# Two key blocks a step in the last attention chunk, and row-sum logarithms spread by transposing a repeated column

## The chip, the cores and the metric

The kernel runs as one program on one core of a Trainium2 chip. The metric is device time in microseconds of one execution, the median of several runs. A core has a matrix engine (TensorE, PE in the profile, with its weight loads as PEld), three elementwise engines (VectorE as DVE, ScalarE as ACT, GpSimd as POOL), a queue engine for transfers (SyncE, SP), an on-chip memory of 128 partitions (SBUF) and eight accumulator banks of 512 f32 columns (PSUM) that the matrix engine writes.

## What is computed

A graph layer followed by a transformer layer, both residual, on 3327 rows of 128 features (padded to 26 blocks of 128). Cut to what matters here:

```python
# graph layer: three attention heads over a dense adjacency
att = where(edge_adj > 0, e_plus[None, :], NEG_INF)
att = where(edge_adj < 0, e_minus[None, :], att)
head = (softmax(att, axis=1) * edge_adj) @ hW          # summed over 3 heads
# transformer layer: causal attention, 4 query heads on 2 key/value heads, head size 32
scores = where(causal, einsum("bhtd,bhsd->bhts", q, k) / sqrt(32), -1e30)
y = einsum("bhts,bhsd->bhtd", softmax(scores, axis=-1), v)
x = x + y @ wo.T
# then a router that gives each row two of eight expert networks
```

For the graph layer the kernel needs, for every row and head, the logarithm of the softmax's denominator, and it needs minus that logarithm along the free dimension, the same in all 128 partitions (the tile NM, 3 heads by 3328 columns), because the weights are computed transposed.

## The kernel before

The program is a sequence of blocks that all engines leave and enter together: normalisation, sparse products of the graph, row sums by bands (`bands_program`), the heads' products (`merged_program`), gated units, the queries, keys and values (`qkv_program`), attention (`attention_program`) and the experts (`experts_program`). Within a block each engine has its own instruction list, written out in order, and semaphores set who waits for whom. There is no scheduler.

**Row sums by bands (lines 405 to 551).** The 26 blocks go in two parts (`HALVES`, 16 and 10 blocks). TensorE sums masked exponentials into PSUM banks 0 to 6 (line 542). For each part VectorE (`shifts`, lines 477 to 508) reduces the sums, finds the largest band, lets ScalarE take one Exp and one Ln (lines 528, 531), and writes NL, minus the logarithm, as a column per block and head. To turn these columns into rows that stand in all partitions, VectorE multiplies the identity by three columns of a block (`diagonals`, line 473, into one of two buffers `b_dg`), TensorE multiplies a matrix of ones by that (line 550, 384 columns, into one of two banks), and ScalarE copies the bank into NM (`spread_out`, line 521). This happens 26 times. The first part's blocks are handed out inside the second part's `shifts`, eight before the wait for Exp and eight before the wait for Ln (`SPARE`); the last ten follow it. When line 542 has ended, SyncE loads the first two adjacency slabs of the next block (line 447).

**The next block** begins with the load of `m_wg` (line 574), and VectorE's first instruction there reads NM (line 586).

**Attention (lines 1363 to 1712).** Queries go in seven chunks, six of four blocks (512 columns) and a last one of two (256 columns). `attention_plan` writes the steps of a chunk: one for each diagonal block, and then one for each earlier key block, 24 for the last chunk. A step on TensorE is `scores` (four f32 matmuls, one a head, and four bf16 matmuls that subtract the row maximum, lines 1519 and 1525), the tasks of that step, then `values` and `sums` of the step before (lines 1543, 1550). ScalarE takes one Exp of all four heads a step (line 1589). There is one set of four PSUM banks for the scores, so `scores` of a step waits for the Exp of the step before:

```python
if n:
    pe.wait_ge(s_e, n)
```

In the last chunk the tasks on TensorE are few: the row maxima of that chunk were found in the chunk before, and behind its third step stands the output projection of the chunk before (`("proj", c)` at `first[c + 1] + 2`, line 1508), which waits for VectorE's divisions. GpSimd writes 40 scatters of routed rows meanwhile (line 1735), and the experts' first load (line 1882) waits for them and for the end of the attention block.

Of the kernel before, what the change touches and what calls it, by code (L numbers as in the profile page):

```python
# [5 lines left out]
P = 128  # L6
N = 3327
NB = (N + P - 1) // P
NP = NB * P
C = 128  # L10
HEADS = 3
# [14 lines left out]
HALVES = [(0, 16), (16, 10)]  # L26
# [387 lines left out]
def bands_program(nc, t, T, MASK, ahead):  # L414
# [15 lines left out]
    with ExitStack() as ctx:  # L430
        sem = lambda name: T["sem"]("s_" + name)
        dg = ctx.enter_context(nc.sbuf_tensor("b_dg", [P, 2, HEADS, P], F32))
        ps = ctx.enter_context(nc.psum_tensor("b_ps", [P, 8, BANK], F32))
        s_dve, s_z, s_exp, s_u, s_sum, s_ln, s_lin, s_diag, s_bc, s_bank = map(
            sem, ("dve", "z", "exp", "u", "sum", "ln", "lin", "diag", "bc", "bank"))
# [4 lines left out]
        PAIRS = [7, 0]  # L440
        SPARE = [[range(0)] * 2, [range(0, 8), range(8, 16)]]
# [8 lines left out]
        def _(v):  # L450
# [18 lines left out]
            def diagonals(blocks):  # L469
                for q in blocks:  # L470
                    if q >= 2:
                        v.wait_ge(s_bc, q - 1)
                    v.tensor_tensor(dg[:, q % 2], T["eye"][:].unsqueeze(1).to_broadcast([P, HEADS, P]),
                                    NL[:, HEADS * q:HEADS * (q + 1)].unsqueeze(2).to_broadcast([P, HEADS, P]),
                                    ALU.mult).then_inc(s_diag, 1)

            def shifts(g, spare):
# [32 lines left out]
            shifts(0, SPARE[0])  # L510
            shifts(1, SPARE[1])
            diagonals(range(16, NB))

        @block.scalar
        def _(a):
            a.wait_ge(s_z, 1)
            a.activation(value, value, ACT.Exp).then_inc(s_exp, 1)
            def spread_out(blocks):
                for q in blocks:
                    a.wait_ge(s_bc, q + 1)  # L520
                    a.copy(NM[:, :, q * P:(q + 1) * P], ps[:, PAIRS[q % 2], 0:HEADS * P].rearrange(
                        "p (h i) -> p h i", h=HEADS)).then_inc(s_bank, 1)
# [12 lines left out]
        @block.tensor  # L535
        def _(pe):
# [9 lines left out]
            for q in range(NB):  # L546
                pe.wait_ge(s_diag, q + 1)
                if q >= 2:
# [817 lines left out]
def attention_plan():  # L1366
# [6 lines left out]
    for c, (q0, nb) in enumerate(QCH):  # L1373
        steps += [(c, q0 + i, i) for i in range(nb)] + [(c, kb, None) for kb in range(q0)]
# [23 lines left out]
def attention_program(nc, t, T, E):  # L1398
# [14 lines left out]
    with ExitStack() as ctx:  # L1413
# [44 lines left out]
        def _(pe):  # L1458
# [53 lines left out]
            def scores(n):  # L1512
                c, kb, i = steps[n]
                q0, col, w = QCH[c][0] * P, 0 if i is None else i * P, width[c]
                if n:
                    pe.wait_ge(s_e, n)
                for h in range(AH):
                    r = slice(HD * h, HD * (h + 1))
                    pe.matmul(S[:, h, col:w], K32[r, kb * P:(kb + 1) * P], Q32[r, q0 + col:q0 + w],  # L1519
                              start=True, stop=False, tile_position=(HD * h, 0))  # L1520
                if n == first[c]:
                    pe.wait_ge(s_mr, number["row", c] + 1)
                for h in range(AH):
                    r = slice(HD * h, HD * (h + 1))
                    m = pe.matmul(S[:, h, col:w], two[r, :], NR[r, c % 2, col:w],  # L1525
                                  start=False, stop=i is None, tile_position=(HD * h, 0))
                if i is not None:
                    for h in range(AH):
                        for r in range(0, P, HD):
                            m = pe.matmul(S[r:r + HD, h, col:col + P], T["eyeb"][:, r:r + HD], T["cmaskT"][:],  # L1530
                                          start=False, stop=True, tile_position=(0, r))
                m.then_inc(s_s, 1)

            def values(n):
                c, kb, i = steps[n]
# [4 lines left out]
                for h in range(AH):  # L1540
                    r = slice(HD * h, HD * (h + 1))
                    g = HD * (h // REP)
                    pe.matmul(O[r, col:w], V[:, kb, g:g + HD], pt[:, n % 2, h, col:w],  # L1543
                              start=n == first[c], stop=False, skip_group_check=True, tile_position=(0, HD * h))

            def sums(n):
                c, kb, i = steps[n]
                col, w = 0 if i is None else i * P, width[c]
                for h in range(AH):
                    m = pe.matmul(D[HD * h:HD * (h + 1), col:w], T["ones"][:, 0:HD], pt[:, n % 2, h, col:w],  # L1550
                                  start=n == first[c], stop=False, skip_group_check=True, tile_position=(0, HD * h))
# [22 lines left out]
        def _(a):  # L1574
# [9 lines left out]
            for n, (c, kb, i) in enumerate(steps):  # L1584
                col, w = 0 if i is None else i * P, width[c]
# [18 lines left out]
        def _(v):  # L1604
# [69 lines left out]
            for n, (c, kb, i) in enumerate(steps):  # L1674
# [622 lines left out]
```

## Time and profile before

| what | value |
|---|---|
| time, median of three runs (lowest to highest) | 1616.7 us (1615.26 to 1622.78) |
| the profiled execution: its own time, and the span of its trace | 1617.27 us, 1615.5 us |
| TensorE busy | 1432.0 us, 89% of the span |
| VectorE, ScalarE, GpSimd busy | 1073.3, 664.4, 100.9 us |
| second part of the row sums, from the last line-542 matmul to the next block's first instruction | 289.4 to 319.0 us |
| last chunk of attention, from its fourth step to the copy of its sums | 1363.7 to 1409.5 us |

The span is the time from the first to the last traced instruction; the 1.8 us between it and the execution's own time lie around it. A busy time is a sum over the span; an engine that is busy may still not be what the end waits for, so the stages that a change touches are read by themselves, in order of time.

### The profile page before, as it was taken

Reading aid. Unit: us, or ns where it says so; the run is one execution under the profiler, and the core shown is the slowest. Engines: PE = TensorE matmul, PEld = TensorE weight load, DVE = VectorE, ACT = ScalarE, POOL = GpSimd, SP = SyncE. Lnnn points to the kernel's source line nnn. Section 1 sums busy time; section 2 is a strip of 40 time slices with the busy share of each in tenths; the row PEclk is TensorE's granted clock in tenths of the full one; section 3 lists DMA queues with packets and bytes.
Section 4 is the critical chain, followed back from the end, with each engine's and each line's share of the span. In section 5 each row is a group of like instructions: output and inputs, shape, how many; then the busy total and the mean of one; then the engine's idle time right before and its main releaser. Section 6 shows DMA issues by size and latency. Waiting matters only on the chain. (4 is left out here: it accounts for less than half of the span.)

```text
span 1615.5 us, 23307 instructions
## 1 busy us (share of the span) xinstructions
PE 1432.0 (89%) x9630; PEld 713.1 (44%) x9630; DVE 1073.3 (66%) x1525; ACT 664.4 (41%) x599; POOL 100.9 (6%) x109
## 2 busy tenths in 40 slices
PE   4898996789999999999895787899989999889992
PEld 4343446334444444444343343333333333467772
DVE  5565643688888888888277868768686765035653
ACT  3000000487767767767255221333434444433330
POOL 0000000000000000000000000000000003500256
PEclk9899997989999999999897859999999999989996
DMA  4576730232232232220100235000000001111233
GB/s 162 186 257 198 251 118 2 109 149 85 85 127 84 85 125 87 85 85 0 45 0 27 100 75 178 2 2 1 2 2 2 2 1 59 44 53 53 71 87 101
DMA packets 58586, 128.67 MB, mean 80 GB/s; under 512 B 6853, under 2 KB 43757, under 8 KB 54765
## 3 DMA queue, kind: packets, MB, share of 16 engines
q1 hardware_dynamic: 55149, 120.31, 22.5%
q0 software_dynamic: 3328, 6.82, 1.4%
q8 instruction: 79, 1.29, 0.3%
q14 instruction: 30, 0.25, 0.0%
HBM read 109.52 MB, written 13.76 MB: 76 GB/s over the span
## 5 line engine op out<-in xcount | busy, mean ns | idle before, releaser
L650 PE MATMUL m_G<-room,m_hw 128*128 128x512 f32 (+1 forms) x1092 | 442.5, 565 | 6.5 <-DVE room L592 6.5
L650 PEld LDWEIGHTS m_G<-room,m_hw 128*128 128x128 f32 x1092 | 208.5, 191 | 242.5 <-issue 225.7
L1632 DVE TENSOR_REDUCE t_pm<-t_M 128x1 f32<-128x512 f32 (+3 forms) x392 | 232.9, 631 | 101.1 <-PE t_M L1472 64.5
L1589 ACT ACTIVATE t_pt<-t_S 128x2048 f32<-128x2048 f32 (+1 forms) x110 | 168.6, 1532 | 278.8 <-PE t_S L1525 181.1
L1472 PE MATMUL t_M<-KA,QA 96*32 96x512 bf16 (+3 forms) x1568 | 140.7, 382 | 28.3 <-DVE t_pm L1632 23.4
L313 PE MATMUL a_ps<-a_at,H 128*128 128x512 f32 (+1 forms) x364 | 158.1, 587 | 0.0
L592 DVE TENSOR_TENSOR room<-room 128x3328 f32<-128x3328 f32 x42 | 150.8, 3619 | 7.0 <-ACT room L620 4.4
L586 DVE TENSOR_SCALAR room<-NM,Ecol 128x3328 f32<-128x3328 f32 x52 | 101.6, 1953 | 65.9 <-PE m_G L650 64.1
L1472 PEld LDWEIGHTS t_M<-KA,QA 96*32 96x32 bf16 x1568 | 39.1, 96 | 168.1 <-DVE t_pm L1632 144.0
L1519 PE MATMUL t_S<-Q,K 32*128 32x512 f32 (+3 forms) x880 | 109.0, 565 | 3.8 <-ACT t_pt L1589 1.2
L622 ACT ACTIVATE room<-room 128x3328 f32<-128x3328 f32 x26 | 77.4, 2976 | 80.6 <-DVE room L586 80.6
L313 PEld LDWEIGHTS a_ps<-a_at,H 128*128 128x128 f32 x364 | 69.5, 197 | 83.9 <-issue 83.2
L1543 PE MATMUL t_O<-t_pt,V 128*32 128x512 f32 (+3 forms) x880 | 98.7, 524 | 0.6 <-ACT t_rec L1582 0.5
L1550 PE MATMUL t_D<-t_pt,ones 128*32 128x512 f32 (+3 forms) x880 | 97.5, 518 | 0.0
L625 ACT ACTIVATE room<-NM,EcolN 128x3328 f32<-128x3328 f32 x26 | 80.0, 3077 | 15.2 <-PE m_G L650 15.2
L620 ACT ACTIVATE room<-room 128x3328 f32<-128x3328 f32 x26 | 77.4, 2977 | 20.5 <-DVE room L586 20.5
L306 ACT COPY NS<-a_ps 128x1792 f32<-128x1792 f32 (+1 forms) x2 | 3.1, 1546 | 199.4 <-PEq L370 199.4
L1735 POOL DMA_INDIRECT xtable<-R,x_slot x52 | 50.1, 964 | 533.7 <-DVE x_slot L1829 518.4
L628 ACT ACTIVATE room<-room 128x3328 f32<-128x3328 f32 x26 | 77.4, 2978 | 0.8
L260 DVE TENSOR_SCALAR room<-a_at 128x1792 fp8e4<-128x1792 f32 (+1 forms) x52 | 53.4, 1026 | 36.0 <-DMA a_at<-in_adjT 35.1
L1938 DVE TENSOR_TENSOR e_hh<-e_sg,e_ps 128x341 f32<-128x341 f32 x66 | 33.7, 510 | 60.7 <-ACT e_sg L2005 51.4
L2005 ACT ACTIVATE e_sg<-e_ps 128x341 f32<-128x341 f32 x66 | 30.1, 457 | 90.0 <-PE e_ps L2075 90.0
(291 smaller groups left out, 1770.1 us busy)
## 6 DMA issues: line engine op xcount, KB each, us to landing
a_at<-in_adjT SPq DMA_DIRECT2D x26, 896.0 KB, 4.8
room<-in_adjT SPq DMA_DIRECT2D x14, 1664.0 KB, 6.7
a_at<-in_adjT SPq DMA_DIRECT2D x26, 768.0 KB, 4.3
XR<-in_adjT SPq DMA_DIRECT2D x6, 1664.0 KB, 7.0
H<-in_adjT SPq DMA_DIRECT2D x6, 1664.0 KB, 7.1
e_xt<-xtable SPq DMA_DIRECT2D x15, 256.0 KB, 3.1
ytable<-e_y SPq DMA_DIRECT2D x15, 256.0 KB, 2.4
q_cs<-in_rope SPq DMA_DIRECT2D x1, 3328.0 KB, 10.8
```

The costliest lines, as they stand in the source:

```text
L313: m = pe.matmul(ps[:, a:a + w], H[:, b.row, :], at[:, b.slot, a:a + w], start=b.start, stop=False, skip_group_check=True)
L586: v.tensor_scalar(ys[n % NY], NM[:, h, :], Ecol[:, b * EROWS + h:b * EROWS + h + 1], 0.0, ALU.add, ALU.min).then_inc(s_z, 1)
L592: v.tensor_tensor(ys[n % NY], ys[n % NY], slots[b % NA], ALU.mult).then_inc(s_w, 1)
L620: a.activation(ys[n % NY], ys[n % NY], ACT.Exp).then_inc(s_y, 1)
L625: a.activation(ys[(n + 2) % NY], NM[:, 2, :], ACT.Relu, scale=-1.0, bias=EcolN[:, b * EROWS + 2:b * EROWS + 3]).then_inc(s_relu, 1)
L650: m = pe.matmul(G[:, k, 0:w], hw[:, b % 2, h * C:(h + 1) * C], ys[n % NY][:, c0:c0 + w], start=(n == 0), stop=(n == HEADS * NB - 1), skip_ ...
L1472: m = pe.matmul(bank[r:r + HD, 0:w], QA[0:STACK, h, q + r:q + r + HD], KA[0:STACK, h // REP, kc * BANK:kc * BANK + w], start=True, stop=no ...
L1519: pe.matmul(S[:, h, col:w], K32[r, kb * P:(kb + 1) * P], Q32[r, q0 + col:q0 + w], start=True, stop=False, tile_position=(HD * h, 0))
L1543: pe.matmul(O[r, col:w], V[:, kb, g:g + HD], pt[:, n % 2, h, col:w], start=n == first[c], stop=False, skip_group_check=True, tile_position ...
L1550: m = pe.matmul(D[HD * h:HD * (h + 1), col:w], T["ones"][:, 0:HD], pt[:, n % 2, h, col:w], start=n == first[c], stop=False, skip_group_che ...
L1589: a.activation(pt[:, n % 2, :, col:w], S[:, :, col:w], ACT.Exp, scale=float(HD) ** -0.5).then_inc(s_e, 1)
L1632: v.tensor_reduce(pm[:, kc, h, s:s + 1], bank[:, 0:w], AX, ALU.max).then_inc(s_mr, 1)
```

## The change

Two separate edits.

**Row sums.** The identity products, their buffer `dg` and the list `SPARE` go. TensorE transposes a single column of NL that is read 128 times (a stride of nought), which gives a bank whose 128 partitions all hold that column as a row. One unit of work q is up to four blocks of one head (512 columns): twelve units for the first part, nine for the second (six of four blocks, three of two), 78 transpositions. Five banks are used in a ring. Each part's units wait for that part's NL alone (`s_nl`). ScalarE copies the twelve first units and every other one after, VectorE the other four. On ScalarE six copies stand ahead of the second part's Exp and three ahead of its Ln.

**Attention.** A step of the last chunk takes two key blocks side by side in the same banks (2 by 256 columns): eight score matmuls of 256 columns, four subtractions of 512 columns that read the 256 row maxima twice, one Exp of 512 columns a head, eight `values` and eight `sums`. The last chunk has 14 steps in place of 26. Other chunks keep one block a step.

```diff
-        PAIRS = [7, 0]
-        SPARE = [[range(0)] * 2, [range(0, 8), range(8, 16)]]
+        RINGED = [7, 0, 1, 2, 3]
+        spread = [(b, min(4, first + nb - b), h) for first, nb in HALVES for b in range(first, first + nb, 4)
+                  for h in range(HEADS)]
+        early = sum(1 for b, _, _ in spread if b < HALVES[0][1])
+        by_act = [q < early or q % 2 == 0 for q in range(len(spread))]
+
+        def given(engine, q, copy, s_own):
+
+            b, nb, h = spread[q]
+            engine.wait_ge(s_bc, q + 1)
+            copy(NM[:, h, b * P:(b + nb) * P], ps[:, RINGED[q % 5], 0:nb * P]).then_inc(s_own, 1)
...
-            def diagonals(blocks):
...
-                diagonals(spare[0])
                 v.wait_ge(s_ln, 2 * g + 1)
...
-                diagonals(spare[1])
                 v.wait_ge(s_ln, 2 * g + 2)
                 step(v.tensor_tensor(Lg, sg, tg, ALU.add))
-                step(v.tensor_scalar(NLg, Lg, -1.0, None, ALU.mult))
+                v.tensor_scalar(NLg, Lg, -1.0, None, ALU.mult).then_inc(s_nl, 1)
...
-            diagonals(range(16, NB))
+            for q in range(early, len(spread)):
+                if not by_act[q]:
+                    given(v, q, v.tensor_copy, s_vec)
+            v.wait_ge(s_nl, 2)
...
+                if g:
+                    for q in range(0, early // 2):
+                        given(a, q, a.copy, s_act)
                 a.wait_ge(s_lin, 2 * g + 1)
                 a.activation(y, y, ACT.Exp).then_inc(s_ln, 1)
-                spread_out(SPARE[g][0])
+                if g:
+                    for q in range(early // 2, 3 * early // 4):
+                        given(a, q, a.copy, s_act)
                 a.wait_ge(s_lin, 2 * g + 2)
                 a.activation(sg, sg, ACT.Ln).then_inc(s_ln, 1)
-                spread_out(SPARE[g][1])
-            spread_out(range(16, NB))
+            for q in range(3 * early // 4, len(spread)):
+                if by_act[q]:
+                    given(a, q, a.copy, s_act)
...
-            for q in range(NB):
-                pe.wait_ge(s_diag, q + 1)
-                if q >= 2:
-                    pe.wait_ge(s_bank, q - 1)
-                pe.matmul(ps[:, PAIRS[q % 2], 0:HEADS * P], T["ones"][:],
-                          dg[:, q % 2].rearrange("p h i -> p (h i)"), start=True, stop=True).then_inc(s_bc, 1)
+            for q, (b, nb, h) in enumerate(spread):
+                if q in (0, early):
+                    pe.wait_ge(s_nl, 1 if q == 0 else 2)
+                if q >= 5:
+                    used = sum(by_act[0:q - 4])
+                    if by_act[q - 5]:
+                        pe.wait_ge(s_act, used)
+                    else:
+                        pe.wait_ge(s_vec, q - 4 - used)
+                for i in range(nb):
+                    n = HEADS * (b + i) + h
+                    m = pe.transpose(ps[:, RINGED[q % 5], i * P:(i + 1) * P], NL[:, n:n + 1].to_broadcast([P, P]),
+                                     T["eye"][:])
+                m.then_inc(s_bc, 1)
...
-        steps += [(c, q0 + i, i) for i in range(nb)] + [(c, kb, None) for kb in range(q0)]
+        each = 4 // nb
+        steps += [(c, [q0 + i], i) for i in range(nb)] + [(c, [kb + j for j in range(each)], None)
+                                                          for kb in range(0, q0, each)]
...
+                for j, kb in enumerate(blocks):
+                    for h in range(AH):
+                        r = slice(HD * h, HD * (h + 1))
+                        pe.matmul(S[:, h, j * w + col:(j + 1) * w], K32[r, kb * P:(kb + 1) * P],
+                                  Q32[r, q0 + col:q0 + w], start=j == 0, stop=False, skip_group_check=True,
+                                  tile_position=(HD * h, 0))
...
+                    rows = NR[r, c % 2, col:w].unsqueeze(1).to_broadcast([HD, count, w - col])
+                    m = pe.matmul(S[:, h, col:col + count * (w - col)].rearrange("p (j q) -> p j q", j=count),
+                                  two[r, :], rows, start=False, stop=i is None, skip_group_check=True,
+                                  tile_position=(HD * h, 0))
...
-            for n, (c, kb, i) in enumerate(steps):
-                col, w = 0 if i is None else i * P, width[c]
+            for n, (c, blocks, i) in enumerate(steps):
+                col, w = 0 if i is None else i * P, len(blocks) * width[c]
```

`values` and `sums` loop over the step's blocks in the same way.

ScalarE's list in the row sums, from the first part's Exp to the end of the block (H and rowed hold the bands and the column results, b_ps is the PSUM tile). Before:

```order
L528 ACTIVATE H<-H 128x576
L531 ACT_TABLE_LOAD
L531 ACTIVATE rowed<-rowed 128x48
L528 ACT_TABLE_LOAD
L528 ACTIVATE H<-H 128x360
L521 COPY NM<-b_ps 128x3x128 x8
L531 ACT_TABLE_LOAD
L531 ACTIVATE rowed<-rowed 128x30
L521 COPY NM<-b_ps 128x3x128 x18
```

And now:

```order
L526 ACTIVATE H<-H 128x576
L531 ACT_TABLE_LOAD
L531 ACTIVATE rowed<-rowed 128x48
L449 COPY NM<-b_ps 128x512 x6
L526 ACT_TABLE_LOAD
L526 ACTIVATE H<-H 128x360
L449 COPY NM<-b_ps 128x512 x3
L531 ACT_TABLE_LOAD
L531 ACTIVATE rowed<-rowed 128x30
L449 COPY NM<-b_ps 128x512 x6
L449 COPY NM<-b_ps 128x256 x2
```

Six copies now stand ahead of the table load and Exp of the second part, three in place of eight ahead of its Ln, and eight in place of eighteen behind it.

TensorE's list in the last chunk, from the projection of the chunk before on (t_S are the scores, t_NR the subtracted maxima, t_O and t_D the weighted values and the sums). Before, and so on for 23 steps:

```order
L1508 MATMUL t_M<-t_wo,t_os 128x128 x4
L1519 MATMUL t_S<-Q,K 128x256 x4
L1525 MATMUL t_S<-t_NR,two 128x256 x4
L1543 MATMUL t_O<-t_pt,V 32x256 x4
L1550 MATMUL t_D<-t_pt,ones 32x256 x4
```

And now, and so on for 11 steps:

```order
L1519 MATMUL t_M<-t_wo,t_os 128x128 x4
L1532 MATMUL t_S<-Q,K 128x256 x8
L1540 MATMUL t_S<-t_NR,two 128x512 x4
L1560 MATMUL t_O<-t_pt,V 32x256 x8
L1568 MATMUL t_D<-t_pt,ones 32x256 x8
```

A step holds twice the score, value and sum matmuls, and as many subtractions of twice the width; the projection still stands behind the third step.

## Rows read from the trace of the kernel before

**Rows 1.** Groups by line, 289 to 319.1 us: busy, mean ns | idle before

```profile
L473 DVE TENSOR_TENSOR b_dg<-eye,rowed 128x384 f32<-128x384 f32 x26 | 14.3, 557 | 7.3 <-PE b_ps L550 6.4
```

**Rows 2.** The timeline, 289 to 319 us: start, duration, engine, line [idle before]

```profile
289.38 0.81 SPq L447 DMA_DIRECT2D room<-in_adjT  x2
...
294.32 0.50 ACT L528 ACTIVATE H<-H 128x360 f32<-128x360 f32 x1 [6.64 <-DVE H L499]
...
302.05 0.53 DVE L502 TENSOR_TENSOR H<-H,XR 128x360 f32<-128x360 f32 x1
...
303.17 0.18 DVE L504 TENSOR_SCALAR rowed<-rowed 128x30 f32<-128x30 f32 x1
...
303.63 1.28 ACT L531 ACT_TABLE_LOAD   x1
...
304.93 0.23 ACT L531 ACTIVATE rowed<-rowed 128x30 f32<-128x30 f32 x1
...
309.49 0.18 DVE L508 TENSOR_SCALAR rowed<-rowed 128x30 f32<-128x30 f32 x1
...
318.24 0.48 ACT L521 COPY NM<-b_ps 128x384 f32<-128x384 f32 x1 [0.17 <-PE b_ps L550]
...
319.03 1.95 DVE L586 TENSOR_SCALAR room<-NM,Ecol 128x3328 f32<-128x3328 f32 x1 [1.79 <-PEq L430]
```

**Rows 3.** Transpositions and copies of the first stage; of lines, ns min/median/max

```profile
26.24 0.79 PEld L338 LDWEIGHTS a_pe<-eye,H 128*128 128x128 f32 x6
...
L338 PEld LDWEIGHTS a_pe<-eye,H x26: 138/230/370, 22.8 to 27.3; 128*128 128x128 f32 x26
L338 PE MATMUL a_pe<-eye,H x26: 273/421/454, 23.0 to 27.5; 128*128 128x128 f32 x26
...
L303 ACT COPY HT<-a_pe x7: 402/586/603, 24.1 to 28.1; 128x512 f32<-128x512 f32 x6, 128x256 f32<-128x256 f32 x1
```

**Rows 4.** Engines by stretch, behind POOL the granted clock; a timeline row

```profile
292.00:293.00 1.00, 0.00 (x0) 0.00 (x0) 0.93 (x3) 0.00 (x0) 0.00 (x0) 0.84 1.00 426
...
893.25:893.50 0.25, 0.25 (x3) 0.25 (x3) 0.00 (x0) 0.23 (x1) 0.00 (x0) 0.65 0.49 213
...
886.92 6.69 PE L1084 MATMUL q_ps<-eye,R 128*128 128x128 f32 x26 [9.74 <-DVE R L1293]
```

**Rows 5.** The timeline of the last chunk: one step, and the end

```profile
1363.73 0.71 PE L1519 MATMUL t_S<-Q,K 32*128 32x256 f32 x8
...
1364.27 0.29 PE L1525 MATMUL t_S<-t_NR,two 32*128 32x256 bf16 x4
...
1364.48 0.64 PE L1543 MATMUL t_O<-t_pt,V 128*32 128x256 f32 x8
...
1364.59 1.02 ACT L1589 ACTIVATE t_pt<-t_S 128x1024 f32<-128x1024 f32 x1 [3.98 <-PE t_S L1525]
...
1364.94 0.61 PE L1550 MATMUL t_D<-t_pt,ones 128*32 128x256 f32 x8
...
1365.67 0.71 PE L1519 MATMUL t_S<-Q,K 32*128 32x256 f32 x8
...
1409.53 0.37 ACT L1581 COPY t_os<-t_O 128x256 f32<-128x256 f32 x1 [1.19 <-PE t_D L1550]
```

**Rows 6.** The timeline of a step of 512 query columns, in the chunk before

```profile
1333.01 0.39 PE L1525 MATMUL t_S<-t_NR,two 32*128 32x512 bf16 x4
...
1333.45 1.88 ACT L1589 ACTIVATE t_pt<-t_S 128x2048 f32<-128x2048 f32 x1 [1.68 <-PE t_S L1525]
```

**Rows 7.** The scatter's last issue, its reader, and landing times of DMAs

```profile
1403.85 0.95 POOL L1735 DMA_INDIRECT xtable<-R,x_slot  x1 [0.31 <-issue]
...
1415.53 4.48 SPq L1882 DMA_DIRECT2D e_xt<-xtable  x4
...
xtable<-R,x_slot POOLq DMA_INDIRECT x52, 2.2
...
DMA to landing us min/median/max: 6.4/8.2/9.9
```

More of the change, by code:

```diff
@@ L431, in bands_program @@
         sem = lambda name: T["sem"]("s_" + name)
-        dg = ctx.enter_context(nc.sbuf_tensor("b_dg", [P, 2, HEADS, P], F32))
         ps = ctx.enter_context(nc.psum_tensor("b_ps", [P, 8, BANK], F32))
-        s_dve, s_z, s_exp, s_u, s_sum, s_ln, s_lin, s_diag, s_bc, s_bank = map(
-            sem, ("dve", "z", "exp", "u", "sum", "ln", "lin", "diag", "bc", "bank"))
+        s_dve, s_z, s_exp, s_u, s_sum, s_ln, s_lin, s_nl, s_bc, s_act, s_vec = map(
+            sem, ("dve", "z", "exp", "u", "sum", "ln", "lin", "diag", "bc", "bank", "corr"))
         block = ctx.enter_context(nc.Block())
@@ L467, in _, with shifts @@
             m.then_inc(s_u, 1)
-            def diagonals(blocks):
-                for q in blocks:
-                    if q >= 2:
[L472 to L477, printed above, removed]
+            def shifts(g):
                 first, nb = HALVES[g]
@@ L504, in shifts @@
                 v.tensor_scalar(sg, sg, 0.5, None, ALU.max).then_inc(s_lin, 1)
-                diagonals(spare[1])
                 v.wait_ge(s_ln, 2 * g + 2)
                 step(v.tensor_tensor(Lg, sg, tg, ALU.add))
-                step(v.tensor_scalar(NLg, Lg, -1.0, None, ALU.mult))
-            shifts(0, SPARE[0])
-            shifts(1, SPARE[1])
-            diagonals(range(16, NB))
+                v.tensor_scalar(NLg, Lg, -1.0, None, ALU.mult).then_inc(s_nl, 1)
+            shifts(0)
+            shifts(1)
+            for q in range(early, len(spread)):
+                if not by_act[q]:
+                    given(v, q, v.tensor_copy, s_vec)
+            v.wait_ge(s_nl, 2)
         @block.scalar
@@ L517, in _ @@
             a.activation(value, value, ACT.Exp).then_inc(s_exp, 1)
[L518 to L522, printed above, removed]
             for g, (first, nb) in enumerate(HALVES):
@@ L545, in _ @@
                 m.then_inc(s_sum, 1)
-            for q in range(NB):
-                pe.wait_ge(s_diag, q + 1)
-                if q >= 2:
-                    pe.wait_ge(s_bank, q - 1)
-                pe.matmul(ps[:, PAIRS[q % 2], 0:HEADS * P], T["ones"][:],
-                          dg[:, q % 2].rearrange("p h i -> p (h i)"), start=True, stop=True).then_inc(s_bc, 1)
+            for q, (b, nb, h) in enumerate(spread):
[12 more added lines that the diff above has]
+                m.then_inc(s_bc, 1)
 def merged_program(nc, t, T, slots, ys):
@@ L1512, in scores @@
             def scores(n):
-                c, kb, i = steps[n]
+                c, blocks, i = steps[n]
                 q0, col, w = QCH[c][0] * P, 0 if i is None else i * P, width[c]
+                count = len(blocks)
                 if n:
                     pe.wait_ge(s_e, n)
[L1517 to L1520, printed above, removed]
+                for j, kb in enumerate(blocks):
[4 more added lines that the diff above has]
+                                  tile_position=(HD * h, 0))
                 if n == first[c]:
@@ L1524, in scores @@
                     r = slice(HD * h, HD * (h + 1))
-                    m = pe.matmul(S[:, h, col:w], two[r, :], NR[r, c % 2, col:w],
-                                  start=False, stop=i is None, tile_position=(HD * h, 0))
+                    rows = NR[r, c % 2, col:w].unsqueeze(1).to_broadcast([HD, count, w - col])
+                    m = pe.matmul(S[:, h, col:col + count * (w - col)].rearrange("p (j q) -> p j q", j=count),
+                                  two[r, :], rows, start=False, stop=i is None, skip_group_check=True,
+                                  tile_position=(HD * h, 0))
                 if i is not None:
@@ L1530, in scores @@
                             m = pe.matmul(S[r:r + HD, h, col:col + P], T["eyeb"][:, r:r + HD], T["cmaskT"][:],
-                                          start=False, stop=True, tile_position=(0, r))
+                                          start=False, stop=True, skip_group_check=True, tile_position=(0, r))
                 m.then_inc(s_s, 1)
             def values(n):
-                c, kb, i = steps[n]
+                c, blocks, i = steps[n]
                 col, w = 0 if i is None else i * P, width[c]
@@ L1539, in values @@
                     pe.wait_ge(s_copy, 2 * c)
[L1540 to L1544, printed above, removed]
+                for j, kb in enumerate(blocks):
+                    for h in range(AH):
+                        r = slice(HD * h, HD * (h + 1))
+                        g = HD * (h // REP)
+                        pe.matmul(O[r, col:w], V[:, kb, g:g + HD], pt[:, n % 2, h, j * w + col:(j + 1) * w],
+                                  start=n == first[c], stop=False, skip_group_check=True, tile_position=(0, HD * h))
             def sums(n):
-                c, kb, i = steps[n]
+                c, blocks, i = steps[n]
                 col, w = 0 if i is None else i * P, width[c]
-                for h in range(AH):
-                    m = pe.matmul(D[HD * h:HD * (h + 1), col:w], T["ones"][:, 0:HD], pt[:, n % 2, h, col:w],
-                                  start=n == first[c], stop=False, skip_group_check=True, tile_position=(0, HD * h))
+                for j in range(len(blocks)):
+                    for h in range(AH):
+                        m = pe.matmul(D[HD * h:HD * (h + 1), col:w], T["ones"][:, 0:HD],
+                                      pt[:, n % 2, h, j * w + col:(j + 1) * w], start=n == first[c], stop=False,
+                                      skip_group_check=True, tile_position=(0, HD * h))
                 m.then_inc(s_pv, 1)
@@ L1673, in _ @@
             first_half, second = choose(v, step, E, 0), place(v, step, E, 0)
-            for n, (c, kb, i) in enumerate(steps):
+            for n, (c, _, i) in enumerate(steps):
                 k = n - first[EARLY] - 3
```

## Prediction

> **What bounds the kernel now.** Over the whole span TensorE is busiest, but the two edits touch two stretches of 30 and 50 us in which it waits, so I read these alone, and in order of time. The first view is the grouping by line from 289 to 319 us. There the 26 identity products of VectorE take 557 ns each, 14.3 us in all, with 7.3 us of idle before them, mostly until TensorE has freed their buffer [rows 1]. VectorE, TensorE and ScalarE pass two buffers round, and none of them is full. The timeline then says what waits behind that. The sums end at 289.38 (SyncE's load waits for them), and the second part's Exp starts at 294.32. Its Ln could follow 1.3 us of VectorE work, but eight diagonals stand between: VectorE begins that work at 302.05, the table load for Ln comes at 303.63, and the second part's logarithms are only ready at 309.49 + 0.18. Ten more diagonals take it to the last copy, 318.24 + 0.48 = 318.7, and the next block's first VectorE instruction follows at 319.03 [rows 2]. Nothing of the next block runs earlier, so every microsecond here is one of the end.
>
> The second view is the timeline of the last chunk. A step there takes 1365.67 - 1363.73 = 1.94 us: 0.54 until the subtractions start, 0.32 until Exp starts, 1.02 of Exp, and 0.06 until the next scores, which wait for it. Values and sums run under the Exp [rows 5]. So a step is a ring of scores and Exp, not a full TensorE. From 1363.73 on, 23 such steps run; the last one's scores start 22 x 1.94 later, at 1406.4, and the copy of the sums starts at 1409.53 [rows 5].
>
> **The row sums, worked out.** Removed: 26 identity products and 26 matmuls of ones. Added: 78 transpositions. The first stage shows the same form (identity moving, an f32 tile as weights): six weight loads took 0.79 us, 0.13 us each, and a result comes after 0.27 us, at the faster clock; the medians of that line, at the slower one, are 0.23 and 0.42 us. A copy of 512 columns takes 0.59 us on ScalarE [rows 3]. No row shows weights read from one repeated column; I bound such a load by 0.13 us below, as the line's shortest is 0.138, and by its longest, 0.37 us [rows 3], and take 0.13 since nothing else in the form differs.
>
> The first part's NL is long written at 289.38, so TensorE starts there, 5 us ahead of the first diagonal. Its first four results stand at 289.4 + 3 x 0.13 + 0.27 = 290.1, and a unit follows every 0.53 us. ScalarE's copies, 0.59 us each, are then the slower side, and five banks keep them apart. Six copies end at 293.7. The table load for Exp, which ran under the sums so far, is now behind them (1.28 us, as the load for Ln [rows 2]): 295.0. This is a cost: Exp starts 0.7 us later than at 294.32 and ends at 295.5. VectorE's three steps take 303.17 + 0.18 - 302.05 = 1.3 us [rows 2], so 296.8; ScalarE copies three units meanwhile, to 297.3, loads the table to 298.5, and its Ln of 0.23 us [rows 2] ends at 298.8. Two VectorE instructions of about 0.2 us give the second NL at 299.2, ten microseconds earlier than now. TensorE has done its 48 early transpositions by then. The other 30 follow: 299.2 + 0.05 + 29 x 0.13 + 0.27 = 303.3, and the last copy, 256 columns on ScalarE (0.40, the shortest copy [rows 3]), ends at 303.7. ScalarE's eight remaining copies fit in, as VectorE takes four; those cost nothing while ScalarE is behind TensorE, and some 0.6 us a copy if it were alone. The block ends **15.0 us** earlier.
>
> What else waits there: the first two adjacency slabs were issued from 289.38 on and landed within 9.9 us [rows 7], by about 300, so they do not become the wait. Everything in the next block is counted from its start and moves with it.
>
> **The last chunk, worked out.** Twice the scores cost 2 x 0.54 = 1.08 us. The subtraction of 512 columns to the start of Exp takes 1333.45 - 1333.01 = 0.44, and an Exp of 2048 elements 1.88 [rows 6]. With 0.06 to the next scores a double step takes 1.08 + 0.44 + 1.88 + 0.06 = 3.46 us against 2 x 1.94 = 3.88. TensorE alone would need 1.08 + 0.33 + 4 x 0.46 = 3.25 (the subtraction up to the values is 0.21 at 256 columns, and 512 columns last 0.10 longer: 0.39 against 0.29; a group of values or sums 0.46 [rows 5, 6]), so it stays hidden, by 0.2 us. Bounds of the step: 3.25 below, 3.88 (no gain) above.
>
> There is a second saving. The chunk's third step stands before the projection, which waits for VectorE's divisions: the Exp behind it had idled 3.98 us before it, where a step in the ring costs ScalarE 1.94 - 1.02 = 0.92 [rows 5]. The double step puts one more block's scores and Exp into that idle time, so from 1363.73 only 22 blocks, 11 double steps, remain. The last scores start at 1363.73 + 10 x 3.46 = 1398.3. Exp starts 1.52 later and ends at 1401.7; values start 0.06 later, sums 0.92 after that, the second group of sums 0.46 later, lasting 0.61 [rows 5]; the copy follows 0.08 behind: 1403.8. That is **5.7 us** earlier than 1409.53; at 3.25 it would be 7.8, at 3.88 1.5.
>
> What is late next: GpSimd's last scatter is issued until 1404.8 and lands 2.2 us later, at 1407.0; its reader starts at 1415.53 [rows 7] and would start at 1409.8. That leaves 2.8 us, so the scatter hides, and it caps this part's gain at 8.5 us.
>
> **Sum.** 1617.3 (the profiled execution: a span of 1615.5 and 1.8 around it; 0.6 above the median of the runs) - 15.0 - 5.7 = **1596.6 us**.
>
> **A rule against it.** Transpositions alone: 26 of them ran from 886.92 to 893.6, and the granted clock rose from 1.2 to 2.4 GHz within 893.25 to 893.5, so here they raise it. Idle since 289.4, TensorE lost the clock between 292 and 293 [rows 4]. The Trainium skill, "TensorE: Matmul & The Clock Gate", Part 4 (PE-mode transpose), says that the full clock doesn't engage for transposes, as they do not count as busy. By that rule the clock would fall here too, and the sum be that of rival (a), 1599.7 us; by the rows it holds, and the sum stays at 1596.6.
>
> **Rivals.**
> (a) The clock falls at about 293 as it does now, and the 30 late transpositions take 0.23 us each: 29 x 0.10 + 0.15 = 3.1 us more, 1599.7. For it: TensorE idles from its last early unit, near 297, to 299.2. Against it: the rise after 26 transpositions. The rule of the Trainium skill named above leads here.
> (b) The double step saves nothing, since the second block's weights go into row groups that the first still uses: 3.88 us, and only the idle time is won, 1.5 us: 1600.8. Against it: subtractions follow scores in the same row groups now, and their start lies within the 0.54.
> (c) Repeated-column weights load at 0.37 us. Then 78 x 0.37 = 28.9 us from 289.4 end at 318.3, the copy at 319, and the row sums gain nothing (0.3 us lost): 1611.9.
> (d) Slower: such loads do not run under the transposition before them. At 0.37 + 0.45 = 0.82 us each (longest of both [rows 3]) 78 take 64 us, to 353.4, and the copy 353.8, 35.1 us late: 1617.3 + 35.1 - 5.7 = 1646.7. It decides from 0.44 us a transposition on, where 78 of them cost the 5.7 us that the last chunk wins. For it: no row shows a repeated column on this engine. Against it: the loads of the same form hide, at 0.13 us apart with results after 0.27.
>
> **How the numbers follow.** My forecast has 0.68, (a) 0.12, (b) 0.09, (c) 0.07, (d) 0.04. The likeliest case has 1594 to 1599 by the bounds of the step and by copies that overlap a little. Cases (a) and (b) together reach 1604; the runs before spread by 1.4 below and 6 above their median. I give 1592 to 1605. Half a per cent, 8.1 us, is about what a measurement can tell from no change. Forecast, (a) and (b) lie beyond it, (c) within it, (d) on the other side: faster 0.89, same 0.07, slower 0.04.
>
> **What would show it.** Right: the second Ln ends near 299 and the next block starts near 304, transpositions 0.13 us apart at full clock; last-chunk scores every 3.46 us, each released by Exp; the experts' first load released by the block, not by the scatter. Wrong: transpositions 0.2 us or more apart, a fallen clock after 293, the Exp of the second part after 296, a step of 3.8 us, or a wait for the slabs at the head of the next block.

## The result, and the profile after

The changed kernel takes 1592.2 us, the median of four runs (1589.3 to 1595.1), beside 1616.0 for the kernel before on the same chip (four runs, 1614.0 to 1622.8). The ratio is 0.9845, with a 95% interval of 0.981 to 0.988. On the 1616.7 us of the runs shown ahead this is 1591.6, where 1596.6 was forecast and 1592 was the low end. It is faster, by somewhat more than was predicted, and 0.4 us outside the range. Timed a second time (below) the same kernel gave 0.9866 (0.9847 to 0.9885), or 1595.0, which is inside.

The profiled execution took 1590.89 us, with a span of 1589.1. That is 26.4 us less span than before, while the predicted sum was 20.7. I read the same two stretches again, in order of time.

**The row sums.** The timeline of the changed kernel, 288.5 to 304.2 us (start, duration, engine, line, operation, out<-in, count [idle before <-releaser]):

```profile
289.01 4.97 PE L558 MATMUL b_ps<-eye,rowed 128*128 128x128 f32 x44
289.20 0.82 SPq L455 DMA_DIRECT2D room<-in_adjT  x2
...
289.65 3.03 ACT L449 COPY NM<-b_ps 128x512 f32<-128x512 f32 x6 [3.45 <-PE b_ps L558]
...
292.71 1.28 ACT L526 ACT_TABLE_LOAD   x1
...
293.69 0.35 DVE L499 TENSOR_SCALAR H<-H 128x360 f32<-128x360 f32 x1
294.07 0.50 ACT L526 ACTIVATE H<-H 128x360 f32<-128x360 f32 x1
...
297.33 0.23 ACT L531 ACTIVATE rowed<-rowed 128x30 f32<-128x30 f32 x1
...
297.82 0.18 DVE L506 TENSOR_SCALAR rowed<-rowed 128x30 f32<-128x30 f32 x1
...
298.06 5.15 PE L558 MATMUL b_ps<-eye,rowed 128*128 128x128 f32 x30 [2.31 <-ACT NM L449]
...
302.77 0.85 ACT L449 COPY NM<-b_ps 128x256 f32<-128x256 f32 x2 [0.69 <-PE b_ps L558]
...
303.93 1.95 DVE L595 TENSOR_SCALAR room<-NM,Ecol 128x3328 f32<-128x3328 f32 x1 [0.48 <-PEq L430]
```

The reader is to see three things. First, 44 transpositions of the first part run in 4.97 us, (4.97 - 0.27) / 43 = 0.11 us apart, and six copies in 3.03: each lasts 0.59 in the median, but they stand (3.03 - 0.59) / 5 = 0.49 apart. Second, the table load for Exp ends at 293.99 and VectorE's last step ahead of Exp at 294.04, so the Exp at 294.07 starts as early as in the kernel before (294.32 [rows 2]). The Ln ends at 297.56, where it ended at 305.16. Third, the 30 late transpositions take 5.15 us, and the next block starts at 303.93, where it started at 319.03 [rows 2]. Counted from the sums' end (289.20 against 289.38) that is 14.9 us.

Why the late ones are slow stands in the engines by stretch (length; busy time and count of PE, PEld, DVE, ACT, POOL; then the granted clock, the DMA share and GB/s):

```profile
298.00:299.00 1.00, 0.94 (x9) 0.95 (x10) 0.00 (x0) 1.00 (x4) 0.00 (x0) 1.00 0.72 306
299.00:300.00 1.00, 1.00 (x9) 1.00 (x8) 0.69 (x1) 0.70 (x3) 0.00 (x0) 0.64 0.00 0
300.00:301.00 1.00, 1.00 (x6) 1.00 (x5) 0.36 (x1) 0.37 (x1) 0.00 (x0) 0.50 0.00 0
301.00:302.00 1.00, 1.00 (x7) 1.00 (x6) 0.33 (x1) 0.51 (x1) 0.00 (x0) 0.50 0.00 0
302.00:303.00 1.00, 1.00 (x8) 0.97 (x6) 0.65 (x1) 0.30 (x2) 0.00 (x0) 0.66 0.00 0
```

The clock is at 2.4 GHz when they begin, falls to 1.2 GHz some 1.2 us later, and is back by 303. Ahead of them TensorE had idled from about 293.98 to 298.06, but for four transpositions of 0.65 us.

**The last chunk.** The timeline of the changed kernel again, from the chunk's first scores to the experts' load:

```profile
1333.47 0.71 PE L1532 MATMUL t_S<-Q,K 32*128 32x256 f32 x8
...
1342.60 1.13 PE L1519 MATMUL t_M<-t_wo,t_os 128*128 128x128 f32 x8 [2.01 <-DVE t_os L1688]
1343.65 2.05 PE L1532 MATMUL t_S<-Q,K 32*128 32x256 f32 x16
...
1348.44 1.15 PE L1532 MATMUL t_S<-Q,K 32*128 32x256 f32 x16
...
1355.11 1.15 PE L1532 MATMUL t_S<-Q,K 32*128 32x256 f32 x16
...
1356.08 0.39 PE L1540 MATMUL t_S<-t_NR,two 32*128 32x512 bf16 x4
...
1356.51 1.88 ACT L1608 ACTIVATE t_pt<-t_S 128x2048 f32<-128x2048 f32 x1 [1.46 <-PE t_S L1540]
...
1358.44 1.15 PE L1532 MATMUL t_S<-Q,K 32*128 32x256 f32 x16
...
1383.78 0.37 ACT L1600 COPY t_os<-t_O 128x256 f32<-128x256 f32 x1 [2.05 <-PE t_D L1568]
1383.79 0.96 POOL L1754 DMA_INDIRECT xtable<-R,x_slot  x1 [0.30 <-issue]
...
1389.28 4.35 SPq L1901 DMA_DIRECT2D e_xt<-xtable  x4
```

A double step takes 1358.44 - 1355.11 = 3.33 us: 0.97 of scores, 0.43 to Exp, 1.88 of Exp and 0.05 to the next scores. The one right behind the projection takes 1348.44 - 1343.65 = 4.79. Its scores last 2.05 in place of 1.15, and the granted clock there is 0.88 in 1343 to 1344, 0.50 from 1344 to 1347 and 0.92 in 1347 to 1348; the same place of the trace before shows 1.00 throughout, a difference that the experiments come back to. From the first scores to the copy of the sums it is 1383.78 - 1333.47 = 50.31 us. Before, the first scores started at 1353.55, so it was 1409.53 - 1353.55 = 55.98 [rows 5]. The chunk gives 5.67 us.

**The rest.** 14.9 and 5.7 make 20.6, and the load of the experts follows the copy 0.5 sooner than before, at 5.50 for 6.00: the chunk's own projection (four matmuls behind the copy) took 0.68 us at a granted clock of 1.00, where it had taken 1.20 at 0.50 in the trace before. Some 5.3 us of the 26.4 then lie in stretches that neither edit touches. The lead is 15.1 us where the next block starts, and 20.1 at the last chunk's first scores. Part of the growth lies in attention around 1040 to 1055 of the kernel before, by stretch (columns as above; the changed kernel's lead grows from 16.9 us at the scores that start here at 1039.16 to 19.5 at the Exp of 1055.43):

```profile
1040.00:1045.00 5.00, 3.57 (x48) 0.96 (x48) 4.80 (x8) 1.02 (x1) 0.00 (x0) 0.86 0.02 3
1045.00:1050.00 5.00, 4.20 (x52) 2.59 (x48) 2.60 (x11) 0.60 (x1) 0.00 (x0) 0.80 0.00 0
1050.00:1055.00 5.00, 4.80 (x50) 1.67 (x48) 3.99 (x7) 0.00 (x0) 0.00 (x0) 0.66 0.00 0
```

and the same steps of the changed kernel:

```profile
1022.00:1027.00 5.00, 3.57 (x60) 1.38 (x64) 4.93 (x9) 1.02 (x1) 0.00 (x0) 1.00 0.00 0
1027.00:1032.00 5.00, 4.00 (x64) 2.04 (x60) 3.94 (x14) 0.60 (x1) 0.00 (x0) 1.00 0.01 3
1032.00:1037.00 5.00, 4.34 (x64) 1.48 (x56) 4.08 (x8) 1.03 (x1) 0.00 (x0) 1.00 0.00 0
```

The instructions are the same, the clock is not. Whether the changed kernel causes that or chance does, the trace alone doesn't tell.

### The profile page after: what moved, and what is told of

The parts are those of the page before. It is cut to its first block and busy times, and to the rows that moved or that the text cites. A ratio compares the mean times of both kernels' runs of the same rounds, so it can differ in the third digit from the quotient of the medians.

```text
span 1589.1 us, 23184 instructions
## 1 busy us (share of the span) xinstructions
PE 1410.3 (89%) x9608; PEld 714.3 (45%) x9608; DVE 1061.0 (67%) x1503; ACT 658.0 (41%) x578; POOL 101.3 (6%) x109
## 5 line engine op out<-in xcount | busy, mean ns | idle before, releaser
L1560 PE MATMUL t_O<-t_pt,V 128*32 128x512 f32 (+3 forms) x880 | 95.1, 517 | 0.6 <-ACT t_rec L1601 0.5
L634 ACT ACTIVATE room<-NM,EcolN 128x3328 f32<-128x3328 f32 x26 | 80.0, 3076 | 14.8 <-PE m_G L659 14.8
```

Source lines behind the costliest of these rows:

```text
L634: a.activation(ys[(n + 2) % NY], NM[:, 2, :], ACT.Relu, scale=-1.0, bias=EcolN[:, b * EROWS + 2:b * EROWS + 3]).then_inc(s_relu, 1)
L1560: pe.matmul(O[r, col:w], V[:, kb, g:g + HD], pt[:, n % 2, h, j * w + col:(j + 1) * w], start=n == first[c], stop=False, skip_group_check=T ...
```

## The experiments

Two questions were open: whether the 5 us outside the two stretches belong to the change, and why the clock falls under the late transpositions and behind the projection. On the first, the theory called P in the expectations is the prediction's own: the two terms are the whole gain, and the rest is chance. Theory R has the rest as real. On the second, theory I has the clock fall because TensorE idled just before; theory S has it fall because transpositions do not hold it. A table behind e8 sets ten executions side by side. All ratios are to the kernel before, run beside them on the same chip.

**e1: the row sums alone.** The last chunk takes one block a step again.

```diff
-        each = 4 // nb
+        each = 1
```

> Only the row-sum half of the change; the last chunk keeps one key block a step. Theory P (the two edits are all, and the further 5 us by which the two first profiles differ is chance in the granted clock of stages that nobody touched): the next block starts 15 us earlier than before, the last chunk keeps its step of 1.94 us, and the time is 15 us below before, ratio 0.991. Theory R (the change also shortens untouched stages every time, because it shifts them against the clock's changes): 19 to 20 us, ratio 0.988.

Measured: 0.991 (0.9893 to 0.9928), 1601.3 us beside 1616.1, so 14.8 us. The next block starts at 302.99, and the 30 late transpositions take 5.16 us. The term of 15.0 stands by itself. In the last chunk, with one block a step, the steps behind the projection start at 1345.30, 1348.28 and 1350.58, so they take 2.98 and 2.30 us where the trace before had 1.94, and the granted clock is 0.50 from 1346 to 1349. The fall behind the projection comes in the old form too.

**e2: the attention alone.** `bands_program` is that of the kernel before.

```diff
-        RINGED = [7, 0, 1, 2, 3]
+        PAIRS = [7, 0]
+        SPARE = [[range(0)] * 2, [range(0, 8), range(8, 16)]]
...
-            for q, (b, nb, h) in enumerate(spread):
```

> Only the attention half; the row sums are those of before. Theory P: nothing moves ahead of the last chunk but for chance; its copy of the sums comes 5.7 us earlier, the experts' first load 5.7 to 6.3 us earlier, ratio 0.996. Theory R: the same in the chunk, and whatever else the trace shows ahead of it should be nought, as nothing is shifted there; ratio 0.996 as well, so it is the sum of this run and the row-sum half that tells.

Measured: 0.9952 (0.9934 to 0.997), 1608.0 us. That is 8.1 us in the medians, and the interval holds 4.8 to 10.7, so the predicted 5.7 too. The next block starts at 318.49, beside the 319.03 of before. The step behind the projection takes 4.79 us here as well (scores at 1359.87, the next at 1364.66).

**e3 and e4: the changed kernel and the kernel before, each once more.** Nothing is edited; e4 tells how far two executions of one kernel lie apart, stage by stage.

> The changed kernel once more, for a narrower interval and a second profile. Theory P: 21 us below before, ratio 0.987, and a profile in which the stretches of lower clock in attention lie elsewhere than in the first. Theory R: 24 to 25 us, ratio 0.9845, and the same stretches as in the first profile of it.

> The kernel before once more, as a control. Ratio 1.000 by both. Theory P: its second profile has its stretches of lower clock in attention elsewhere than the first, and the start of the last chunk moves by some us against the start of attention. Theory R: the same stretches, at 1040 to 1055 and 1300 to 1305 us, and the same distance.

Measured: e3 0.9866 (0.9847 to 0.9885), 1594.3 us; e4 0.9997 (0.9985 to 1.0009). The gains of e1 and e2 add up to 0.0090 + 0.0048 = 1.4%, beside e3's 1.3%. In e4 attention's Exps start up to 1.5 us later than in the first trace of the kernel before, then up to 1.7 earlier, and at the end 0.3 earlier; in e3 they start from 1.8 us earlier to 1.5 later than in the first trace of the changed kernel. The shift changes where the clock falls in one trace and not in the other. The stretch in which the first pair differed has it the other way round in the second: the granted clock is 1.00 from 1040 to 1055 in e4, and 0.66 in 1025 to 1030 and 0.75 in 1030 to 1035 in e3 (1300 to 1305, which R named too, is low in both traces of the kernel before, at 0.50 and 0.65). The interval of e1 leaves out R's 0.988, and that of e3, barely, its 0.9845. P fits, and R falls. In e4 the clock also falls behind the projection, as in e1; its timeline there:

```profile
1360.98 1.54 PE L1508 MATMUL t_M<-t_wo,t_os 128*128 128x128 f32 x8 [2.56 <-DVE t_os L1669]
1362.44 1.24 PE L1519 MATMUL t_S<-Q,K 32*128 32x256 f32 x8
...
1365.35 0.71 PE L1519 MATMUL t_S<-Q,K 32*128 32x256 f32 x8
...
1367.29 0.71 PE L1519 MATMUL t_S<-Q,K 32*128 32x256 f32 x8
```

The step takes 2.91 us, and the next one 1.94 again. So the trace on which I predicted was the one of the three in the old form that had no fall there.

**e5: the projection one step later.** In the last chunk only it stands behind the fourth step, when VectorE's divisions are done.

```diff
-        tasks[first[c + 1] + 2][2].append(("proj", c))
+        tasks[first[c + 1] + (3 if c + 2 == len(QCH) else 2)][2].append(("proj", c))
```

> The changed kernel with the projection of the chunk before put one step later in the last chunk, so that TensorE does not stand behind VectorE's divisions. Theory I (TensorE's idle time of 2.0 us ahead of the projection costs twice: itself, and a first double step at 1.2 GHz, 4.8 us in place of 3.33): the fourth step's scores start 1.6 us earlier, the clock stays at 2.4 GHz there, the projection adds about 0.9 us to its step, and the copy of the sums stands 2.2 us nearer to the chunk's first scores (48.1 in place of 50.3 us). Rival (the clock falls there for the narrow matmuls of the chunk's first steps, whatever TensorE waits for): it falls all the same, and the chunk is shorter by 0.7 us at most. The scatter lands about 53 us after the chunk's first scores, so the experts' first load can come 2.3 us nearer at most; then the load waits for the scatter and not for the block. Ratio to before 0.985 to 0.987.

Measured: 0.9853 (0.9828 to 0.9879), 1592.8 us. Its timeline in the last chunk:

```profile
1335.40 0.71 PE L1532 MATMUL t_S<-Q,K 32*128 32x256 f32 x8
...
1343.90 1.15 PE L1532 MATMUL t_S<-Q,K 32*128 32x256 f32 x16 [1.40 <-ACT t_pt L1608]
...
1347.06 1.16 PE L1519 MATMUL t_M<-t_wo,t_os 128*128 128x128 f32 x8
1348.15 1.15 PE L1532 MATMUL t_S<-Q,K 32*128 32x256 f32 x16
...
1383.48 0.37 ACT L1600 COPY t_os<-t_O 128x256 f32<-128x256 f32 x1 [2.05 <-PE t_D L1568]
...
1385.79 0.96 POOL L1754 DMA_INDIRECT xtable<-R,x_slot  x1 [0.30 <-issue]
...
1390.34 4.46 SPq L1901 DMA_DIRECT2D e_xt<-xtable  x4
```

The wait for VectorE is gone from the projection, and the granted clock is 1.00 throughout 1336 to 1351. The copy comes 1383.48 - 1335.40 = 48.1 us after the first scores, 2.2 earlier than the 50.3. But the load comes 54.9 after them, where it came 55.8 after them in the changed kernel, so only 0.9 us arrives, where 2.3 had been expected at most. GpSimd's last issue ends at 1386.75, and the load follows 3.59 us later. In e8, below, it follows 3.58 later (1392.82 to 1396.40); in the changed kernel 4.53 (1384.75 to 1389.28), where the chain behind the copy ends last. This points to the scatters as the next bound. A kernel with earlier scatters was not tried.

**e6: the idle time of TensorE filled.** Three products of 512 columns, whose results nobody reads, go into a free bank, one ahead of the last four early transpositions and two behind them.

```diff
                 m.then_inc(s_bc, 1)
+                for _ in range({10: 1, 11: 2}.get(q, 0)):
+                    pe.wait_ge(s_lin, 3)
+                    pe.matmul(ps[:, 4, :], T["ones"][:], T["HTR"][:, 0:BANK], start=True, stop=True)
```

> The changed kernel with three f32 matmuls of 512 columns into a bank that nobody reads, in the two gaps in which TensorE waits for copies and for the second logarithms. Theory I (the clock falls under the late transpositions because TensorE stood idle in those gaps): it stays at 2.4 GHz to the end, the 30 late transpositions take 3.6 to 4 us in place of 5.15, and the next block starts 1.2 us earlier. Theory S (transpositions do not hold the clock, as the rule weighed in the prediction has it): it falls within the late transpositions as before, and they take 5 us.

Measured: 1590.7 us, one run. Its timeline, and one row by stretch:

```profile
293.96 1.13 PE L563 MATMUL b_ps<-HT,ones 128*128 128x512 f32 x2
...
295.46 1.88 PE L563 MATMUL b_ps<-HT,ones 128*128 128x512 f32 x4
...
297.92 3.49 PE L558 MATMUL b_ps<-eye,rowed 128*128 128x128 f32 x30 [0.59 <-DVE rowed L506]
```

```profile
298.00:302.00 4.00, 3.41 (x30) 3.17 (x30) 2.41 (x4) 3.28 (x7) 0.00 (x0) 1.00 0.14 60
```

The same 30 transpositions start 0.14 earlier than in the changed kernel and take 3.49 in place of 5.15. The clock stays at 2.4 GHz, and the next block starts at 302.14, 1.8 us earlier, 1.7 of it counted from the sums' end. Their kind has not changed, only what TensorE did ahead of them, as I has it. The late transpositions follow close behind products here; whether a long run of them alone holds the clock is left to e7.

**e7: a long run of transpositions.** Behind the early ones stand 48 more of a repeated column, and 48 of a full 128x128 tile.

```diff
                 m.then_inc(s_bc, 1)
+                if q == 11:
+                    pe.wait_ge(s_lin, 3)
+                    for k in range(96):
+                        data = NL[:, 0:1].to_broadcast([P, P]) if k < 48 else T["HTR"][:, 0:P]
+                        pe.transpose(ps[:, 4, 0:P], data, T["eye"][:])
```

> The changed kernel with 96 more transpositions into a bank that nobody reads, behind the 48 early ones: 48 of the same repeated column, then 48 of a full 128x128 tile, so that TensorE does nothing but transposing for some 15 us with one short gap. Theory I: the granted clock stays at 2.4 GHz through all of them, 0.11 us apart for the column and the full tile at 0.13 us. Theory S: it falls to 1.2 GHz among the 96 and stays there, 0.21 us apart. The block gets 5 to 15 us longer by either.

Measured: 1598.6 us, one run. Its timeline, and the engines by stretch:

```profile
294.20 5.40 PE L565 MATMUL b_ps<-eye,rowed 128*128 128x128 f32 x48
...
299.44 5.40 PE L565 MATMUL b_ps<-eye,HT 128*128 128x128 f32 x48
...
304.68 3.44 PE L558 MATMUL b_ps<-eye,rowed 128*128 128x128 f32 x30
```

```profile
294.00:300.00 6.00, 6.00 (x58) 6.00 (x57) 0.86 (x4) 3.59 (x7) 0.00 (x0) 1.00 0.58 247
300.00:305.00 5.00, 5.00 (x48) 5.00 (x47) 0.00 (x0) 0.00 (x0) 0.00 (x0) 1.00 0.00 0
305.00:309.00 4.00, 3.12 (x29) 2.87 (x27) 2.56 (x5) 2.50 (x5) 0.00 (x0) 1.00 0.00 0
309.00:311.00 2.00, 0.00 (x0) 0.00 (x0) 2.00 (x3) 0.00 (x0) 0.00 (x0) 1.00 0.74 192
311.00:312.00 1.00, 0.76 (x2) 0.30 (x2) 1.00 (x1) 0.00 (x0) 0.00 (x0) 0.76 0.77 293
```

For 14 us TensorE does nothing but transpositions, and the granted clock is 1.00 in every row; it falls at 311, after TensorE stood idle. S falls, and with e6 theory I holds. Both kinds take 5.40 us for 48, 0.11 us apart: a repeated column costs what a full tile costs. The 0.13 that I had expected for the full tile was a miss.

**e8: e5 and e6 together.** Both edits as above.

> Both of the last edits: the projection one step later, and the three filling matmuls in the row sums. If theory I holds in both places, 3.4 us below the changed kernel, ratio to before 0.984 to 0.986, and to the changed kernel not clearly apart from 1; if it holds in neither, the time of the changed kernel.

Measured: 0.984 (0.982 to 0.986), 1591.2 us. The late 30 take 3.49 us, the copy comes 48.1 us after the first scores and the load 54.9 after them: both effects are there. By e6 and e5 they are worth 1.7 and 0.9 us, 2.6 in all or 0.16%, for the 3.4 expected. Its interval overlaps both of the changed kernel's (0.981 to 0.988 and 0.9847 to 0.9885), so a version that beats the changed kernel is not shown.

**Ten executions side by side**, from their timelines, in us: from the first instruction of the block behind the row sums to the last chunk's first scores (the same instructions in all ten), from there to the copy of the sums, and to the experts' load.

| execution | middle | to the copy | to the load | clock behind the projection |
|---|---|---|---|---|
| before | 1034.5 | 56.0 | 62.0 | stays |
| e4, before again | 1032.4 | 57.3 | 63.1 | falls |
| e1, one block a step | 1032.1 | 57.4 | 62.9 | falls |
| e2, two blocks | 1031.2 | 50.3 | 55.8 | falls |
| after | 1029.5 | 50.3 | 55.8 | falls |
| e3, after again | 1030.0 | 50.4 | 56.0 | falls |
| e6 | 1031.7 | 50.3 | 55.9 | falls |
| e7 | 1032.9 | 48.9 | 54.9 | stays |
| e5, projection later | 1032.2 | 48.1 | 54.9 | stays |
| e8, projection later | 1037.5 | 48.1 | 54.9 | stays |

The middle spreads over 8 us with no difference in its code. Its mean is 1032.7 over the three executions with the old row sums and 1032.3 over the seven with the new, so no gain of the edits shows there, though means over so few executions could hide one of a microsecond. The 5 us of the first pair of traces are 2.4 in the second (e4 and e3), and are put down to chance. The last chunk gives 57.35 - 50.3 = 7.0 us where the clock falls in both forms and 56.0 - 48.9 = 7.1 where it stays in both. The 5.7 of the first pair compares one without a fall with one that has it; that it equals the forecast is luck. To the load it is 63.0 - 55.9 = 7.1 and 62.0 - 54.9 = 7.1.

## Why the prediction came out as it did

The sign, the place and most of the size were right. The row sums gave 14.9 us for the 15.0 of the sum, though several numbers inside missed and made up for each other, so that so close a hit is luck. The last chunk, compared like for like, gave 7.0 for 5.7: this is the term that was mis-sized. Together they are 21.9. All nine runs of the changed kernel have a median of 1593.5 us, 22.5 below the 1616.0 of before; the 0.6 left is within the intervals.

| step of the prediction | forecast | measured |
|---|---|---|
| transpositions apart, early | 0.13 | 0.11 |
| copies of 512 columns, apart | 0.59 | 0.49 |
| the second part's Exp starts | 295.0 | 294.07 |
| Ln ends, second NL stands | 298.8, 299.2 | 297.56, 298.00 |
| the late 30, from NL to their last result | 4.1 | 5.2 |
| last copy ends | 303.7 | 303.62 |
| double step | 3.46 | 3.33 |
| last chunk | 5.7 | 7.0, like for like |
| experts' load released by | the block | the block |

- **The row sums.** The 0.7 us by which Exp should have been late did not come: a copy does last 0.59 [rows 3], but the next starts 0.49 after it, and the sum had put one behind the end of the other, so the table load fitted in beside VectorE. The 0.13 between transpositions came from six weight loads [rows 3] among which the spacing changed: the transpositions of that stage stand 0.21 apart up to 26.45 and 0.11 from there to 27.22, so 0.11 stood in the trace before. The second NL stood 1.2 us earlier than forecast, and the fallen clock took that back.
- **Rival (a)** came true in its mechanism and in about half of its price. The clock fell, later than at 293 since the early transpositions held it until TensorE went idle, and only some 20 of the 30 ran at 1.2 GHz: e6 puts its price at 5.15 - 3.49 = 1.7 us, where the rival had 3.1. A fallen clock was one of the signs that I had named for being wrong. I had named the idle time as what spoke for it, and gave it 0.12 all the same, because I held the rise under 26 transpositions [rows 4] against it. That row shows that transpositions raise the clock; it doesn't show that the clock holds through idle time.
- **The rule that I set against the rows.** In e7 the granted clock is 2.4 GHz in every stretch of a run of transpositions 14 us long. By the Trainium skill, "TensorE: Matmul & The Clock Gate", Part 4 (PE-mode transpose), the full clock doesn't engage for transposes; the trace of e7 disagrees. The clock did fall in the changed kernel, but e6 and e7 together show that it was for the idle time ahead of them.
- **Rivals (b), (c) and (d)** did not come. The step takes 3.33, not 3.88. A weight load of a repeated column takes 137 ns in the median, not 0.37 us, and the loads run under the transposition before them.
- **The step that failed** is the size of the double step in the term of the last chunk: "Twice the scores cost 2 x 0.54 = 1.08 us." The doubled scores took 0.97: the second half cost 0.43, so 0.11 of the 0.54 passes only once. That is 3.33 for 3.46 in each of the ten steps counted, 1.3 us, and 5.7 + 1.3 is the 7.0 measured. With both terms as measured the sum is 1617.3 - 14.9 - 7.0 = 1595.4, inside the range. The first measurement, 1591.6, lies 3.8 below that: 0.6 because the sum started from the profiled execution and not from the median, and 3.2 that no step accounts for, less than the spread of the middle. The double step's Exp and the way to it (1.88, 0.43) were as forecast, and TensorE's work stayed hidden.
- **The clock behind the projection** was not in the prediction at all. TensorE waits there for VectorE's divisions, by 2.55 us before and 2.01 after, and the clock fell in six of eight traces with that wait. It costs 1.4 us in both forms, so it drops out of the gain. e5 and e8, which take the wait away, show no fall. That speaks for the wait as the cause, and against the chunk's narrow matmuls, which e5 and e8 have too; two executions without the wait don't show it. Why it stayed in two traces with the wait is open.
- **The cap by the scatter.** I had the load 8.5 us earlier at most, 2.2 us behind GpSimd's last issue. In e5 and e8, where the copy is earliest, it follows that issue by 3.59 and 3.58. By them, and by e7, the load comes 54.9 us after the first scores at the earliest, for 62.0 in the trace before [rows 7], so the cap is 7.1, and the changed kernel stays 0.9 above that floor.
- **The range.** "Everything in the next block is counted from its start and moves with it" holds only in the mean: the middle wanders by several us from execution to execution. The runs before spread by 1.4 below their median and 6 above. I let that widen the range upwards alone and set its low end by the terms; with 1.3 us missing in one term the first measurement fell 0.4 us under it.

## What to carry to other kernels

Where engines pass small buffers round, moving the work to an engine that can start ahead of the wait also moves up what stood in line behind it: here the second part's logarithms stood 11.5 us nearer to the sums' end. When a step is doubled, don't double its measured length: what passes once ahead of the first result doesn't come twice. And one trace shows one course of the clock: behind each wait of a few microseconds on TensorE price the next work at both levels, in both kernels, and give the range that spread on both sides.

## What was not expected of the hardware

- f32 transpositions of 128x128 stand 0.11 us apart at 2.4 GHz with results after 0.27, and their weights may be one column read 128 times at the same price (e7: 48 of each in 5.40 us).
- The fall of the clock came late: it was still 2.4 GHz when work began again at 298.06, and fell within 299 to 300, under a busy TensorE. The same is seen in e7, whose transpositions end near 308 and whose clock falls at 311 to 312.
- A stretch of 1030 us with the same instructions took from 1029.5 to 1037.5 us in ten executions, with the granted clock falling at other places.
